# Reordering the first two attention steps, and where the second conditioning's gathers and the last output weights' low halves are made

**Profile.** One profiled execution on the slowest core, in us unless ns is written; L12 is line 12 of the kernel. 1 busy time (PEld: TensorE's weight loads), 2 busy tenths in 40 slices (PEclk: granted clock), 3 DMA queues, 4 the chain that ended last, 5 costly groups with the idle time before them and its releaser, 6 DMA issues.

```text
span 449.4 us, 7679 instructions
## 1 busy us (share of the span) xinstructions
PE 399.4 (89%) x2587; PEld 322.5 (72%) x2587; DVE 282.3 (63%) x684; ACT 196.6 (44%) x499; POOL 203.6 (45%) x221
## 2 busy tenths in 40 slices
PE   1585779999999999879899999998999999999836
PEld 0464558898988888766788888675777777777624
DVE  2577886777878778873665555696444444444416
ACT  3366243544544354365424335654444444444510
POOL 4685131312122131255455552137777777777510
PEclk9969889999999999989999999999999999999968
DMA  5981000000000007306997000202233333333259
GB/s 177 305 240 23 2 1 0 1 1 0 0 0 0 0 0 192 91 2 184 226 254 157 1 1 0 72 24 82 95 106 105 98 101 107 103 105 98 82 193 297
DMA packets 36714, 39.65 MB, mean 88 GB/s; under 512 B 5345, under 2 KB 31889, under 8 KB 36561
## 3 DMA queue, kind: packets, MB, share of 16 engines
q1 hardware_dynamic: 31521, 26.72, 21.1%
q0 software_dynamic: 5024, 12.59, 8.8%
q10 hardware_dynamic: 144, 0.00, 0.0%
HBM read 31.05 MB, written 8.26 MB: 87 GB/s over the span
## 4 chain that ended last, share of the span: by engine, by line
PE 74%; DVE 8%; DMA 6%; POOL 5%; issue 3%; ACT 3%; SPq 1%; DVEq 0%; POOLq 0%; ACTq 0%
PE qbanks L820 13%; PE bank L839 9%; PE bank L503 7%; PE bank L505 7%; PE bank L504 7%; PE qbanks L503 5%; PE qbanks L505 5%; PE qbanks L504 5%; PE bank L533 3%; POOL crows L1256 2%; PE qbanks L810 2%; PE bank L829 2%; DMA back<-expert_rows 2%; PE bank L543 2%; PE bank L553 2%
## 5 line engine op out<-in xcount | busy, mean ns | idle before, releaser
L820 PE MATMUL qbanks<-w,xT 128*128 x188 | 63.6, 461 | 1.0 <-ACT xT L1168 1.0
L1372 POOL DMA_INDIRECT expert_rows<-yb,sidx x47 | 46.4, 987 | 19.2 <-issue 10.7
L1364 POOL DMA_INDIRECT xg<-feature_rows,gidx x47 | 45.8, 975 | 14.2 <-issue 13.0
L839 PE MATMUL bank<-w_s,aT 88*128 x188 | 48.5, 379 | 1.4 <-DVE aT L1757 1.4
L1763 DVE TENSOR_TENSOR prod<-h,qbanks 128x176 f32<-128x176 f32 x47 | 15.8, 337 | 52.1 <-ACT h L1176 52.1
L839 PEld LDWEIGHTS bank<-w_s,aT 88*128 88x128 f32 x188 | 35.4, 189 | 14.1 <-issue 1.9
L1317 POOL TENSOR_TENSOR qk<-qk,rot 128x512 f32<-128x512 f32 x16 | 20.6, 1287 | 49.8 <-DVE rot L1461 49.8
L820 PEld LDWEIGHTS qbanks<-w,xT 128*128 128x128 f32 x188 | 32.0, 190 | 11.3 <-issue 1.4
L503 PE MATMUL bank<-wo_h,oT_h 128*128 128x256 f32 x128 | 36.8, 288 | 0.7 <-DVE oT_l L1602 0.7
L505 PE MATMUL bank<-wo_h,oT_l 128*128 128x256 f32 x128 | 35.8, 280 | 0.0
L504 PE MATMUL bank<-wo_l,oT_h 128*128 128x256 f32 x128 | 35.7, 279 | 0.0
(11 more groups left out here) (241 smaller groups left out, 1091.2 us busy)
## 6 DMA issues: line engine op xcount, KB each, us to landing
w<-in_L_ffn_w_routed SPq DMA_DIRECT2D x4, 1408.0 KB
back<-expert_rows SPq DMA_DIRECT2D x7, 512.0 KB, 6.6
w_s<-in_L_ffn_w_routed SPq DMA_DIRECT2D x2, 1408.0 KB
wqkv<-in_L_ffn_wq SPq DMA_DIRECT2D x4, 512.0 KB, 6.8
wo_raw<-in_L_ffn_wo SPq DMA_DIRECT2D x4, 512.0 KB, 4.3
wa<-in_L_ffn_qnorm_w SPq DMA_DIRECT2D x1, 1024.0 KB, 10.1
wg_s<-in_L_ffn_wg SPq DMA_DIRECT2D x2, 512.0 KB, 5.6
wu_s<-in_L_ffn_wu SPq DMA_DIRECT2D x2, 512.0 KB, 6.7
```

The lines of the kernel that those rows point to most:

```text
L820: last = pe.matmul(qbanks[:, 2 + i % 2, 0:2 * HID], xT[i % 2][:, k, :], w13[:, k, bass.ds(e, 1), :].rearrange("p a n -> p (a n)"), start=k ...
L839: last = pe.matmul(down_bank[i % 2][:, 0:D], aT[i % 2][0:HC, k, :], w2_s[0:HC, k, bass.ds(e, 1), :].rearrange("p a n -> p (a n)"), start=k ...
L1364: nc.gpsimd.indirect_dma_start(xg[i % RING][:], None, feat[:, :], bass.IndirectOffsetOnAxis(ap=gidx[:, i:i + 1].bitcast(U32), axis=0),).th ...
L1372: nc.gpsimd.indirect_dma_start(yrows[:, :], bass.IndirectOffsetOnAxis(ap=sidx[:, i:i + 1].bitcast(U32), axis=0), yb[i % RING][:], None,).t ...
```

**Old kernel.**

| what | us |
|---|---|
| time, median of 3 runs (lowest, highest) | 451.46 (450.09, 451.51) |
| the profiled execution's own time | 452.19 |
| span of the profiled execution | 449.4 |
| TensorE, matmul: busy over the span | 399.4 |
| VectorE / ScalarE / GpSimd: busy over the span | 282.3 / 196.6 / 203.6 |

**Reference program.**

```python
x = x + L0_ffn(einsum('bct,bcd->bdt', x, cw0[idx0]))   # first layer
x = x + L1_ffn(einsum('bct,bcd->bdt', x, cw1[idx1]))   # second layer
# L0_ffn(r):
h = rmsnorm(r, ln1_w); q = rmsnorm(h @ wq, qn_w); k = rmsnorm(h @ wk, kn_w); v = h @ wv
q, k = rope(q), rope(k)                     # 16 query heads on 4 key heads, 32 rows, causal
x1 = r + softmax(mask(q @ k.T / sqrt(128))) @ v @ wo
x1 + sum_e combine_e * (silu(t @ wg_e) * (t @ wu_e)) @ wd_e,  t = rmsnorm(x1, ln2_w)   # top 2 of 8
```

**Change tried.** The diff, cut to its core (semaphore renumbering elsewhere is left out). Step 1 takes the loop's order: the first two head transposes come ahead of the K columns, the Q columns are spread between the head transposes, and the scores come before the last two Q banks. In step 0 the Q columns are spread among the conditioning's matmuls, which write other banks; the powers of tiles 1 to 7 are done in two parts; and the loads are in another order (the first Q piece ahead of x, the query norm's weights behind the last Q piece). ScalarE makes the high halves of the output weights inside step 1 instead of ahead of it. Of their low halves VectorE makes two pieces and GpSimd the other two, and TensorE awaits the latter in the loop, ahead of head 8. Of the second conditioning's gathers six stay in step 0, in other places, and two are in step 1.

```diff
@@ -253,6 +253,7 @@
         s_zero1 = sem("wbd1_zeroed")
         s_wh = sem("piece_high")
         s_wl = sem("piece_low")
+        s_wlp = sem("output_piece_low_by_pool")
         s_c0 = sem("cond0_rows")
         s_res = sem("cond0_copied")
         s_ssq = sem("squares_summed")
...
+        def cond_bank(t):
+            if t == 0:
+                return qbanks[:, 0, 0:D]
+            if t == T - 1:
+                return X3[:, 0:D]
+            return [X0, X1][(t - 1) // 2 % 2][:, (t - 1) % 2 * D:((t - 1) % 2 + 1) * D]
+
...
@@ -438,17 +447,18 @@
             sp.dma_start(lnw[:], lnw12).then_inc(s_cst, 16)
             load_piece(1)
             sp.wait_ge(s_crow[0], 16)
-            sp.dma_start(xin[:, 1:T, :], x_v[:, 1:T, :]).then_inc(s_x[1], 16)
+            load_piece(2)
             sp.dma_start(cosT[:], c_cos).then_inc(s_tab[0], 16)
             sp.dma_start(sinT[:], c_sin).then_inc(s_tab[0], 16)
             sp.dma_start(wa[:, H:QK, :].rearrange("p h d -> p (h d)"), row_to_all(kn_w)).then_inc(s_tab[0], 16)
-            load_piece(2)
-            sp.dma_start(wa[:, 0:H, :].rearrange("p h d -> p (h d)"), row_to_all(qn_w)).then_inc(s_tab[1], 16)
-            sp.dma_start(mask[:], c_mask.bitcast(BF16)).then_inc(s_msk, 16)
-            sp.dma_start(identb[:], c_identb.bitcast(BF16)).then_inc(s_msk, 16)
+            sp.dma_start(xin[:, 1:T, :], x_v[:, 1:T, :]).then_inc(s_x[1], 16)
             for n in range(3, NPIECE + NWO):
                 sp.wait_ge(s_wst[n - 2], 16)
                 load_piece(n)
+                if n == NPIECE - 1:
+                    sp.dma_start(wa[:, 0:H, :].rearrange("p h d -> p (h d)"), row_to_all(qn_w)).then_inc(s_tab[1], 16)
+                    sp.dma_start(mask[:], c_mask.bitcast(BF16)).then_inc(s_msk, 16)
+                    sp.dma_start(identb[:], c_identb.bitcast(BF16)).then_inc(s_msk, 16)
...
             def cond0(lo, hi):
 
                 for t in range(lo, hi):
-                    if t >= 4:
-                        pe.wait_ge(s_res, t - 3)
-                    pe.matmul(qbanks[:, t % 4, 0:D], wbd0[:, t, :], xin[:, t, :],
+                    if t == T - 1:
+                        pe.wait_ge(s_vc, 1)
+                    elif t >= T // 2:
+                        pe.wait_ge(s_res, 4 if t == T // 2 else 3)
+                    pe.matmul(cond_bank(t), wbd0[:, t, :], xin[:, t, :],
...
@@ -619,38 +631,37 @@
...
+                def next_rows_T():
+                    pe.wait_ge(s_kpost, t + 1)
+                    rows_T(t + 1)
+
                 if t0:
                     pe.wait_ge(s_x[1], 16)
                     pe.wait_ge(s_wbd[0], 2 * BT)
                     cond0(1, T // 2)
+                if end:
+                    output(CUTS[0], CUTS[1], par)
+                if q:
+                    q_columns(0, 1)
+                if t0:
                     pe.wait_ge(s_wbd[0], 3 * BT)
                     cond0(T // 2, T)
-                    pe.wait_ge(s_res, T)
...
-                if q and (wo or not mid):
-                    q_columns(0, 1)
                 if mid:
                     pe.wait_ge(s_qrot, 2 * t)
                     heads_T(3)
                     pe.wait_ge(s_trD, 2 * t - 1)
                     heads_T(4)
-                if q and (wo or not mid):
+                if q:
                     q_columns(1, 2)
                 if mid:
                     pe.wait_ge(s_trA, 3 * t)
                     pe.wait_ge(s_trD, 2 * t)
                     scores()
-                def next_rows_T():
-                    pe.wait_ge(s_kpost, t + 1)
-                    rows_T(t + 1)
-
                 if q:
-                    if wo:
-                        next_rows_T()
-                    q_columns(0 if mid and not wo else 2, 4)
-                    if not wo:
-                        next_rows_T()
+                    next_rows_T()
+                    q_columns(2, 4)
+                if t0:
+                    pe.wait_ge(s_res, T)
                 if wo:
                     if q:
                         pe.wait_ge(s_vc, t + 1)
@@ -661,8 +672,12 @@
                     for i in range(4):
                         features0(i)
                     output(CUTS[1], CUTS[2], par)
-                if wo:
-                    output(CUTS[2] if end else FRONT, H if end else AROUND, par)
+                if wo and end:
+                    output(CUTS[2], H, par)
+                elif wo:
+                    output(FRONT, H // 2, par)
+                    pe.wait_ge(s_wlp, NWO // 2)
+                    output(H // 2, AROUND, par)
                 if mid:
...
-            pe.wait_ge(s_wl, NPIECE + NWO)
+            pe.wait_ge(s_wl, NPIECE + NWO // 2)
...
@@ -1039,17 +1054,22 @@
                 if q and (wo or not mid):
                     kv(t, par, mid)
                 if t0:
+                    piece_high(3)
+                    piece_high(4)
                     squares0(1, T // 2)
-                    piece_high(3)
+                    piece_high(5)
                     squares0(T // 2, T)
-                    piece_high(4)
-                    piece_high(5)
+                if mid and not wo:
+                    piece_high(NPIECE)
+                    piece_high(NPIECE + 1)
                 if mid:
                     heads_copy(t, 3)
-                if q and (wo or not mid):
+                if mid and not wo:
+                    piece_high(NPIECE + 2)
+                    piece_high(NPIECE + 3)
+                if q:
                     for n in range(2):
                         q_squares(t, n, mid)
-                if q and wo:
...
-                if mid and not wo:
-                    for n in range(3):
-                        q_squares(t, n, mid)
-                elif q and not wo:
-                    q_squares(t, 2, mid)
                 if q:
                     q_squares(t, 3, mid)
-                    if not wo:
-                        rows_high(t + 1, 1 - par)
...
             step(0, 0, mid=False, wo=False, t0=True)
-            for n in range(NPIECE, NPIECE + NWO):
-                piece_high(n)
             step(1, 1, wo=False)
-            act_e.wait_ge(s_ms, 2)
+            act_e.wait_ge(s_ms, 3)
...
-            def step(t, par, q=True, mid=True, k=True, end=False):
+            def wo_low(i):
+
+                pool.wait_ge(s_wh, NPIECE + i + 1)
+                r = slice(4 * i, 4 * i + 4)
+                nc.gpsimd.tensor_tensor(wo_l[:, r, :], wo_raw[:, r, :], wo_h[:, r, :].bitcast(F32),
+                                        ALU.subtract).then_inc(s_wlp, 1)
+
+            def step(t, par, q=True, mid=True, k=True, low=False, end=False):
...
+                if low:
+                    wo_low(2)
+                    gather(1, 6, s_crow1)
+                    gather(1, 7, s_crow1)
...
+                        if low and i == 0:
+                            wo_low(3)
...
-            for t in range(4):
-                gather(1, t, s_crow1)
+            gather(1, 0, s_crow1)
             pool.wait_ge(s_ms, 2)
-            nc.gpsimd.tensor_tensor(rms[:, 1:T], rms[:, 1:T], mhalf[:, 1:T], ALU.pow).then_inc(s_rms, 1)
-            for t in range(4, T):
+            nc.gpsimd.tensor_tensor(rms[:, 1:4], rms[:, 1:4], mhalf[:, 1:4], ALU.pow).then_inc(s_rms, 1)
+            gather(1, 1, s_crow1)
+            gather(1, 2, s_crow1)
+            pool.wait_ge(s_ms, 3)
+            nc.gpsimd.tensor_tensor(rms[:, 4:T], rms[:, 4:T], mhalf[:, 4:T], ALU.pow).then_inc(s_rms, 1)
+            for t in range(3, 6):
                 gather(1, t, s_crow1)
             step(0, 0, mid=False, k=False)
-            step(1, 1)
+            step(1, 1, low=True)
...
             def rows0(lo, hi):
                 for t in range(lo, hi):
-                    dve.wait_ge(s_c0, t + 1)
-                    V.tensor_copy(x1[:, t, :], qbanks[:, t % 4, 0:D]).then_inc(s_res, 1)
+                    dve.wait_ge(s_c0, t + (2 if t in (1, 5) else 1))
+                    V.tensor_copy(x1[:, t, :], cond_bank(t)).then_inc(s_res, 1)
...
-                if mid and not wo:
-                    piece_low(NPIECE)
...
                 if mid and not wo:
-                    piece_low(NPIECE + 1)
+                    dve.wait_ge(s_rms, 3)
                 if t0:
 
                     rows0(1, T // 2)
                     dve.wait_ge(s_crow[2], 16 * (T - T // 2))
                     place(0, wbd0, T // 2, T)
-                    piece_low(2)
+                    dve.wait_ge(s_ssq, 4)
+                    V.tensor_scalar(rms[:, 1:4], ssq[:, 1:4], 1.0 / D, EPS, ALU.mult, ALU.add).then_inc(s_ms, 1)
+                    piece_low(3)
                     rows0(T // 2, T)
-                    piece_low(3)
-                    dve.wait_ge(s_ssq, T)
-                    V.tensor_scalar(rms[:, 1:T], ssq[:, 1:T], 1.0 / D, EPS, ALU.mult, ALU.add).then_inc(s_ms, 1)
-                    piece_low(4)
                     dve.wait_ge(s_rms, 2)
...
                 if t0:
```

(31 more changed lines are left out.)

**Predicted.** TensorE was taken to set the pace from step 2 on, so step 2's start decides: its query transposes at 60 to 62 against 61.35 us, the middle 0.4 us gained, gave 451.0 us most likely, range 448.5 to 453.0.

**After the run.** About level: a run takes 0.37% more time than it did.

The change made the kernel slower by a little: 452.23 us against 450.66 us (medians of 20 runs each), a ratio of 1.0037 with a 95% interval of 1.002 to 1.0053, that is 0.9 to 2.4 us. The profiled execution after has a span of 450.6 us.

The account below looks back on a forecast made before the run.

Parts of the forecast that it names:

- the count: Step 1's first query transposes (near 40 us) to step 2's: 20 to 22 us, starting at 60 to 62 against 61.35.
- step 1's K and V columns: In step 1: moved behind the first query transposes, leaving TensorE idle through that chain (0.75 us first product, 1.26 us addition).
- the four high halves on ScalarE: Inside step 1, about 1.05 us each, two ahead of squares and exponential; some 2 us can delay softmax and step 2's queries.
- The start of step 2 sets the end: From step 2 on TensorE sets the pace (busy 23.94 of 24 us); a shift there reaches the end nearly whole.
- The query power of step 0: Step 0: starts near 36.0 instead of 36.89 us, about 1 us sooner, with three gathers still ahead of it.
- The scores of step 1: Step 1: no longer wait behind an output low half on VectorE; counted as a gain, without its own size.
- The slow way: Step 1: high halves hold the exponential by the full 2 us while the power awaits its gathers; about 453.0 us.

**Why the prediction was wrong.**

The forecast was 451.0 us and no real change, in a range of 448.5 to 453.0. The time, 452.23, lies inside the range, but the kernel became slower by 1.6 us (0.9 to 2.4), outside the 0.3% either way that was called likeliest.

**The main cause, not in the forecast.** The change put VectorE's second output low half at the very end of step 1, while TensorE awaits all of VectorE's low halves ahead of the loop, before it does anything of step 2. TensorE stood still for 7.1 us there, until 61.78, though what step 2's first transposes need was there at 56.54 us (the low half of the values that frees their bank) and what the next four need at 57.29 (the query addition). With that wait moved to head 4 of the output product, where the low half is first read, and nothing else changed, the kernel took 446.57 us, 0.9916 of the kernel before. So the rest of the change gains about 3.9 us (450.52 - 446.57), and this one wait takes about 5.5 back (the ratios to the kernel before differ by 1.0037 - 0.9916 = 1.2% of 450.66). In the kernel before, its last low half put at the end of step 1, with nothing else changed, cost 5.5 us by itself (455.98 against 450.52).

**What failed in the forecast.** Its step was: "From the new first transposes near 40 us I count 20 to 22 us to those of step 2", from step 1's first query transposes to those of step 2, which the kernel before starts at 61.35. The start was right (39.70). But the query transposes of step 2 started at 62.68, so the count measured 23.0 us, where the kernel before has 20.0 (61.35 - 41.37). Two things were wrong in it:

- **The wait ahead of the loop was put at nothing, without a reason.** With this wait moved to the reader, the same interval was 17.3 us (56.10 - 38.83), 5.7 less. Of these, 5.2 lie between step 1's scores and the transposes, where the wait stood (15.03 against 9.85 to the first of the eight). The other 0.5 lie ahead of the scores, where TensorE's granted clock was 0.69 in the one trace and 0.84 in the other.
- **Without the wait the count was too long, by 3 to 5 us.** It made the interval up to 2 us longer than in the kernel before; the rest of the change made it 2.7 us shorter. The forecast held that step 1's K and V columns now stand behind its first query transposes. They don't: those lines were not changed, and the trace has the twelve passes starting from 31.31 to 33.80 us, ahead of the wait for the queries. It held that the four high halves on ScalarE may delay the exponential by some 2 us. In the trace it starts at 50.22, and VectorE's subtraction that it needs ended at 50.16 (49.38 + 0.78): under 0.1 us. And it put no number on the largest gain that the traces show, at step 1's values (the products of the softmax with V): they start 6.75 us behind step 1's scores instead of 10.34, since they no longer wait for the next tile's rows behind all four Q banks. No run has this part of the order alone.

That the time still fell inside the range is luck: a count that was too long met a wait that was overlooked. The late wait holds the key transposes as well, which had run at 60.51 in the kernel before, so the K columns of step 2 started at 63.39 instead of 61.92.

**What was right.** The start of step 2 sets the end: when the wait ahead of the loop was moved, TensorE's scores of step 2 came 6.1 us earlier (65.23 against 71.32) and the span fell by 5.6 (450.6 to 445.0). The query power of step 0 did remain behind three gathers and gained 1.7 us (35.23 against 36.89), where 1 was forecast. The scores of step 1 did stop waiting for a low half on VectorE. The slow way that the forecast named (the high halves holding the exponential) was not the one that came about.

**What stays open.** The two traces before and after differ by 0.74 us at the scores of step 2 (70.58, 71.32) and by about 0.7 at the scores of the later steps; their spans differ by 1.2 (449.4, 450.6), the medians by 1.6. The start differs from execution to execution: with the same code in all that they wait for, step 1's scores came between 44.91 and 46.75 us. So the size of the loss rests on the medians, its cause on the experiments.

**What to carry to other kernels.**

A wait on a counting semaphore ahead of a loop makes all that it counts a condition of the first instruction in the loop, whatever reads it. Who moves a producer to "idle time" at the end of an engine's order has to look for every wait on its semaphore, also those that the diff doesn't move, and place the wait in front of the reader. And a reordering is read in the whole function: what the diff leaves standing decides as much as what it moves.

**What the runs showed of the hardware.**

VectorE and GpSimd held each other up over whole instructions. VectorE's low half (128x1024, two inputs in SBUF) takes 1.2 us alone, and took 3.42 us when, made earlier in step 1, it was issued while GpSimd's own low half was running (45.40, GpSimd until 47.75). GpSimd's took 3.15 to 3.16 us when VectorE was at the same kind of work as it began, and 2.35 to 2.38 otherwise; its query addition took 2.18 to 2.20 us instead of 1.27 beside one late low half of VectorE, and 3.31 beside two. The Trainium skill, SBUF — State Buffer, section "SBUF: two separate sides", says that the pair of ports that the two share is an exclusive lock, also for a VectorE instruction with two SBUF inputs against a GpSimd one that reads SBUF: one has it for the whole instruction, and "the other fully blocks". The trace agrees: 47.75 - 45.40 = 2.35 us of standing still and about 1.1 us of work make the 3.42.

GpSimd's small powers were held up in the same way. One of one column took 0.54 to 0.59 us, of three 1.79, of four 1.37, and of seven 2.16 in the kernel before, which doesn't follow the number of columns. But each of the last three began while VectorE was making a weight low half. Counted from the end of that low half (25.69, 29.70 and 29.45 us), they took 0.75, 0.91 and 1.38 us, which does. Splitting the power in two so cost 1.0 us more of GpSimd (1.79 + 1.37 - 2.16), about 0.7 of it in standing behind a second low half. Both powers lie on the chain of waits to step 0's query power; what it would give to make those low halves at another time was not tried.
